# Loads of x in six slots of 6 tiles from two queues, in place of three slots of 12 tiles from one

**Profiler page.** One profiled execution on the slowest core, in us unless ns is written; L12 is line 12 of the kernel. 1 busy time (PEld: TensorE's weight loads), 2 busy tenths in 40 slices (PEclk: granted clock), 3 DMA queues, 4 the chain that ended last, 5 costly groups with the idle time before them and its releaser, 6 DMA issues.

```text
span 200.8 us, 3050 instructions
## 1 busy us (share of the span) xinstructions
PE 69.2 (34%) x1264; PEld 58.2 (29%) x1264; DVE 107.4 (53%) x95; POOL 0.4 (0%) x5
## 2 busy tenths in 40 slices
PE   0000470450550540630720720711712703604773
PEld 0000360340440530520620620611602602503662
DVE  0699970850940931922912913904905806607994
POOL 0000000000000000000000000000000000000000
DMA  6999999999999999999999999999999999999990
GB/s 223 531 400 400 470 460 401 401 460 470 392 411 450 470 421 431 401 470 460 401 393 470 460 392 411 460 460 392 421 450 460 421 421 421 460 392 431 393 359 2
DMA packets 3169, 83.31 MB, mean 415 GB/s; under 512 B 480, under 2 KB 864, under 8 KB 1120
## 3 DMA queue, kind: packets, MB, share of 16 engines
q1 hardware_dynamic: 3168, 83.30, 96.7%
HBM read 83.30 MB, written 0.00 MB: 415 GB/s over the span
## 4 chain that ended last, share of the span: by engine, by line
DMA 82%; DVE 11%; PE 3%; issue 2%; SPq 1%; DVEq 0%
DMA x_ring<-x_all 82%; DVE masks L127 10%; PE acc L204 3%; DVE sums L179 0%; SPq L93 0%; SPq L92 0%; SPq L103 0%; DVE sums L193 0%; DVE y L195 0%; DVEq L156 0%
## 5 line engine op out<-in xcount | busy, mean ns | idle before, releaser
L204 PE MATMUL acc<-weights,masks 128*128 (+1 forms) x1248 | 68.4, 222 | 106.7 <-DVE masks L127 106.6
L127 DVE TENSOR_SCALAR masks<-x_ring 128x2048 bf16<-128x2048 int32 (+4 forms) x55 | 59.6, 1146 | 60.6 <-DMA x_ring<-x_all 60.3
L204 PEld LDWEIGHTS acc<-weights,masks 128*128 128x128 bf16 x1248 | 57.6, 120 | 117.5 <-issue 115.9
L127 DVE TENSOR_SCALAR masks<-x_first 128x2048 bf16<-128x2048 int32 x27 | 31.3, 1224 | 23.6 <-DMA x_first<-x_all 23.6
L215 PE MATMUL acc<-weights,ones 1*128 1x51 bf16 x8 | 0.5, 217 | 22.0 <-DVE weights L138 22.0
L215 PEld LDWEIGHTS acc<-weights,ones 1*128 1x128 bf16 x8 | 0.4, 113 | 22.0 <-DVE weights L138 22.0
L131 DVE TENSOR_TENSOR left<-raw 128x2528 f32<-128x2528 f32 x1 | 2.8, 2795 | 6.7 <-DMA raw<-w_all 6.7
L138 DVE TENSOR_TENSOR weights<-left,weights 128x2686 bf16<-128x2686 f32 x1 | 3.0, 2958 | 0.0
L136 DVE TENSOR_TENSOR left<-raw,weights 128x2686 f32<-128x2686 f32 x1 | 3.0, 2957 | 0.0
L132 DVE TENSOR_REDUCE emb_sq<-left 128x158 f32<-128x2528 f32 x1 | 2.8, 2786 | 0.0
L137 DVE CAST weights<-left 128x2686 bf16<-128x2686 f32 x1 | 1.6, 1564 | 0.0
(11 more groups left out here) (2 smaller groups left out, 0.2 us busy)
## 6 DMA issues: line engine op xcount, KB each, us to landing
x_ring<-x_all SPq DMA_DIRECT2D x8, 6144.0 KB, 36.6
x_first<-x_all SPq DMA_DIRECT2D x3, 6144.0 KB, 36.5
x_first<-x_all SPq DMA_DIRECT2D x1, 6272.0 KB, 20.3
x_first<-x_all SPq DMA_DIRECT2D x1, 3072.0 KB, 29.3
x_ring<-x_all SPq DMA_DIRECT2D x2, 1024.0 KB, 18.3
raw<-w_all SPq DMA_DIRECT2D x1, 1343.0 KB, 5.9
x_ring<-x_all SPq DMA_DIRECT2D x1, 512.0 KB, 20.2
x_ring<-x_all SPq DMA_DIRECT2D x1, 256.0 KB, 20.4
```

The lines of the kernel that those rows point to most:

```text
L127: return nc.vector.tensor_scalar(masks[m][:, cols], x, 0.0, None, ALU.is_gt)
L204: last = nc.tensor.matmul(acc[:, j, 0:PARTS * COLS], mask[:, j * P:(j + 1) * P], w, start=False, stop=stop)
```

**Timings so far.**

- time, median of 3 runs: 202.58 us (202.58 to 203.0)
- profiled execution, its own time: 202.63 us
- its span: 200.8 us
- busy share: TensorE matmul, VectorE: 34%, 53%
- bytes read from HBM, mean rate over the span: 83.30 MB, 415 GB/s
- chain that ended last: transfers, VectorE, TensorE: 82%, 11%, 3%

**Task.**

```python
mask = (x > 0).astype(emb_w.dtype)              # x: int32 [1024, 20000]
ev = mask @ emb_w                               # emb_w: [20000, 16]
rowsq = jnp.sum(emb_w * emb_w, axis=1)
sum_sq = mask @ rowsq
second = 0.5 * (jnp.sum(ev * ev, axis=-1) - sum_sq)
linear = g_bias + mask @ bias_w
y = linear + second[:, None]
```

**Patch.** A slot holds 6 tiles and there are six, so the ring has the same size; the number of rounds stays. Blocks of even number are issued by SyncE, blocks of odd number by ScalarE, which had no instructions of its own before; each waits for the masks of the block that held the slot before. The weights, the first block and the whole tail stay with SyncE.

```diff
-CHUNK = 12
-SLOTS = 3
+CHUNK = 6
+SLOTS = 6
...
             sp.dma_start(x_first[:, :], x_all[:, 0:QCOLS + CHUNK * BATCH]).then_inc(s_x[0], 16)
-            for c in range(1, SLOTS):
+            for c in range(2, SLOTS, 2):
                 sp.dma_start(slot[c], in_dram(c * CHUNK, CHUNK)).then_inc(s_x[c], 16)
-            for c in range(SLOTS, ROUNDS * SLOTS):
+            for c in range(SLOTS, ROUNDS * SLOTS, 2):
                 sp.wait_ge(s_mask, PIECES * (c - SLOTS + 1))
                 sp.dma_start(slot[c % SLOTS], in_dram(c * CHUNK, CHUNK)).then_inc(s_x[c % SLOTS], 16)
...
+        @block.scalar
+        def _(act):
+            for c in range(1, SLOTS, 2):
+                act.dma_start(slot[c], in_dram(c * CHUNK, CHUNK)).then_inc(s_x[c], 16)
+            for c in range(SLOTS + 1, ROUNDS * SLOTS, 2):
+                act.wait_ge(s_mask, PIECES * (c - SLOTS + 1))
+                act.dma_start(slot[c % SLOTS], in_dram(c * CHUNK, CHUNK)).then_inc(s_x[c % SLOTS], 16)
```

**Estimate beforehand.** The prediction took the DMA transfers to bound the kernel. It summed to the same bytes at the same rate, a few tenths either way at the ends: 202.7 us, no measurable change, range 201.6 to 204.3 us.

**Outcome.** The edit cost 0.56% of the run time.

The change made the kernel slower: 203.78 us (median of 4 runs, 203.64 to 203.93) against 202.58 us (4 runs, 202.53 to 203.0), a ratio of 1.0056 with a 95% interval of 1.0043 to 1.0068. The profiled execution took 203.93 us, with a span of 202.1 us against 200.8.

What follows compares the result with a forecast made beforehand.

Steps and rivals of the forecast that it cites:

- likeliest case: Whole kernel: a time within 0.2% of before, no measurable change, given a chance of 0.41.
- the transfers bound the kernel throughout: Middle stretch: DMA engines busy for a share of 1.00 at 432 GB/s, VectorE working 7.26 of 19 us.
- slots freed earlier bring nothing: Block loads: finer slots free space earlier, but the queue was never dry, so that buys nothing.
- the weights would land up to 7.3 us later and cost nothing: Start: weights share engines with tiles 6 to 11, landing up to 7.3 us later, first masks too, off the path.
- where 33 was forecast: Start: first slot free near 33 us, long before the first 36 tiles have landed at 50.54 us.
- the tail would end as before: End: tail in order through SyncE's queue, last masks starting 12.2 us after the last full block, transfer-bound as before.
- no loss is visible there: Tail's first six tiles, already in shorter packets: 7.21 us after the block before, against 7.27 us for half a block.
- the sum: Whole kernel: the same bytes at the same rate, giving 202.7 us.
- The way to a slower kernel: Transfers: alternating queues or twice the packets lower the rate by 1%, costing 1.9 us; slower by over 0.2%: 0.33.

**Why the prediction was right in part, and wrong in its likeliest case.**

The main cause of the measured 1.2 us: the loads' packets were halved from 48 to 24 KB, and every packet carries a fixed cost of about 9 ns on engines that are busy all the time. With the halved packets alone, from one queue, the kernel took 203.60 us against 202.60, and 203.59 us when the three slots of 12 tiles were kept and each load was only cut in two: 1.0 of the 1.2 us. The cost grows with the count: at packets of 8 KB in as many transfers as before, the kernel took 206.85 us.

Point by point:

- That the transfers bound the kernel throughout, and that slots freed earlier bring nothing, held. The DMA share stayed at 1.00, and slots of 6 or of 12 tiles gave the same time with the same packets (203.60 and 203.59 us).
- That the weights would land up to 7.3 us later and cost nothing held. They let VectorE begin its masks at 29.39 instead of 22.18 us, 7.2 us late, and the first slot was freed at 32.9 us, where 33 was forecast. With two queues, packets of 48 KB and the last full block in the tail's queue the masks began at 37.03 us, and the time was that of before.
- That the tail would end as before held: 12.2 us from the last full block to the last masks, before and after.
- The step that failed was "no loss is visible there" for shorter packets: the sum put them at nothing, and alone they cost 1.0 us. The step compared 7.21 us, the interval from the last full block to the tail's first six tiles, with 7.27 us, half of a regular interval, and read the shorter packets as no slower. That interval is no measure of the rate. In the kernel whose blocks are all of 24 KB packets it is again 7.21 us, while its regular interval is 7.30. It is some 0.09 us short for a reason that these runs do not show, and the loss sought was 0.04 us in 7.27. The packet records of the same trace had the answer: 916 ns for a 24 KB packet of the tail, 1816 ns for a 48 KB packet.
- The way to a slower kernel was named, with 1% of the rate lost to alternating queues or to twice as many packets. The packets lost about half a per cent, and the queues nothing that could be measured: with two queues, packets of 48 KB and the last full block in the queue of the tail the ratio to before was 1.000 (0.999 to 1.001). The measured time lies inside the range of 201.6 to 204.3 us because the range was wide enough for such a loss, not because the sum held: that gave 202.7 us and no measurable change, with a chance of 0.41 against 0.33 for a slower kernel.

Of the 1.2 us about 0.2 are not accounted for by the packets. In its second measurement the change stood 1.0 us above before, so they may be spread between runs. The traces show one place where the profiled executions differ: an interval between two blocks near the middle, into which the single packet of the instruction queue falls. In the two profiled executions of the change (203.93 and 203.83 us) it is 0.8 and 0.6 us longer than the kernel's regular interval; in the two one-queue kernels with the same packets (203.57 and 203.58 us) it is 0.4 and 0.2 us longer. That is enough for the difference, without any cost of the second queue elsewhere; whether the queues make that interval longer was not tested.

The Trainium skill, in "DMA: Bandwidth & Descriptors", section "Why small descriptors are slow (HBM only)", names a fixed overhead of each packet inside the DMA engine. The traces agree that each packet has a fixed cost, of some 9 ns, and that it is still seen at 24 KB: 0.08 us in 14.53. That it is the overhead which the page means, no run shows.

**What to carry to other kernels.**

Where the DMA engines are busy all the time, count packets as well as bytes: a cost of some 9 ns a packet is nothing in one transfer and half a per cent in a stream of 24 KB packets. In these runs it went with the length of the contiguous rows, and neither the size of the slots nor the number of transfers changed it. A second issuing queue adds no bandwidth to engines that are full; it changes the order in which data land. Here the last large block had to stand ahead of the small tail, in the same queue: beside it, in the other queue, it cost 3.1 us. To price a change of half a per cent in a stream, take a mean over many regular steps or the duration of the packets themselves (here 11.2 ns a further packet, against 9.5 ns by the steps), not one interval at a joint of two stages.

**What the hardware showed that was not expected.**

Loads that were cut into bands of 64 or of 32 partitions, issued one behind the other from one queue, moved 206 GB/s with a DMA share of 1.00, half of the 431 to 433 GB/s of loads over 128 partitions, and the kernel took 392 us instead of 202.7. The Trainium skill, in "SBUF — State Buffer", section "Door 1: The DMA port swizzle (why `[64,N]` ≈ `[32,N]`)", has partitions 0 to 63 reach no more than 8 of 16 ports, and no more than 0 to 31 do. The runs agree with it: both band widths gave the same time, at half the rate. That the ports are the cause was not tested apart.

The order of landing across two queues was worth more than the change itself. With blocks of 12 tiles, the last of which shared the engines with the tail in the other queue, it landed 3.6 us late (185.44 instead of 181.81 us) and the kernel took 205.70 us, at an undisturbed 433 GB/s; with that block moved to the tail's queue it took 202.72 us.

Two queues were served row by row. The weights have eight rows of 10.5 KB on each engine. In the packet records such a row (404 ns) and a row of ScalarE's queue take turns, so that the engines start the next weight rows every 1.3 us beside rows of 24 KB (916 ns) and every 2.2 us beside rows of 48 KB (1816 ns). So the weights landed 5.9 us after issue alone, 13.1 us beside the shorter rows and 20.7 us beside the longer ones.
